# Feed forward of a conditional sequence block: up projections by seven products of quarters, in passes of 256 features

## The chip, the cores and the metric

One core of a Trainium2 chip runs the whole program in a single launch. The metric is device time in microseconds; three runs of the kernel before are shown, and beside them one profiled execution, from which all rows come. TensorE (PE) multiplies, VectorE (DVE) and ScalarE (ACT) work on its results, GpSimd (POOL) prepares weights, SyncE (SP) issues every DMA.

## The reference, cut to what matters

The input is two sequences of 2048 tokens with 512 features. Each sequence carries ids that pick a category, a language and an expert. Four residual layers follow one another:

```
x = x + x @ W0[cat] + b0[cat]
x = x + (x @ A[lang].T) @ B[lang].T + emb[lang]
x = x + w0 * ffn(x, Wi0[e], Wi1[e], Wo[e]) + w1 * ffn(x, sWi0, sWi1, sWo)
x = x + layernorm((gelu(x @ Wsoma + b) * gate(x)) @ Wout)
ffn(x, a, b, c) = (gelu(x @ a) * (x @ b)) @ c          # 512 -> 2048 -> 512
```

`w0` and `w1` are a softmax over a small gate that reads the first token's two feed forward results. `gate(x)` in the last layer holds two causal moving averages along the tokens. Everything is float32; nearly all the arithmetic is in the two feed forwards.

## The kernel before

The tokens are worked in four blocks of 1024 (`body`, the middle two in a loop), each in two halves of 512; features lie on the partitions, tokens along the free axis. A float32 product is three products of a split operand (`three`, L541 to L545): every operand has a high part, of the type fp32r, and a low part, the rest. So each weight and each activation needs a pair `_hi` and `_lo`.

The feed forward of a block (the expert's, then the shared one) runs over eight groups of 512 features, four each. In a group there are eight steps `s`, one for a half and 128 features. A step makes 12 products for the gate projection (`gate_products`) and 12 for the linear one (`linear_products`), each over four contraction tiles into a PSUM bank of its own, and 12 for the down projection (`down`), which adds into banks 0 to 3 over four steps. The down piece of a step stands behind the up products of the next step in TensorE's queue, so that GELU (ScalarE, L880), the product with the linear part (VectorE, L1203), the high part (ScalarE, L884) and the low part (VectorE, L1207) have the time of the next step. Every four steps `evacuate` (L1172) adds the four banks into `acc` in SBUF, and `token0` keeps the first token for the gate.

Weights come by DMA into `raw_a`, `raw_b`, `raw_c` (1 MB each, one set a group). GpSimd alone makes both parts of them (`split`: the high part by a multiplication with ones at L425, the low part by a subtraction at L429), quarter by quarter, as TensorE finishes with the quarter before (`refill`). In block 0 it also splits the last layer's weights (`part`), which go out to HBM as pairs and are loaded from there by every block.

The last layer's weights take the same three slots. Its two halves overlap on VectorE and ScalarE; near its end come, in TensorE's queue: output rows of half 0, the next block's category product for half 0 (`category`), the `temporal` product of half 1, the transposes `z2_rows(1)`, the output rows of half 1 and the next block's category product for half 1. VectorE does the layer norms of half 1 under that product; `z_rest` makes the low part of the next block's input.

All engines run from queues written out by hand, in order, with semaphores between them; nothing is reordered. The change and the steps of the prediction touch the feed forward on all engines, `category`, `z_tiles`, `z_parts`, `z_rest`, `u_part`, `u_rest`, the set-up of the second sequence's low-rank weights (`turned`, `codes`, `corrections`, `matrix_parts`), and SP's loads.

## Time and profile before

| | us |
|---|---|
| three runs, median (lowest, highest) | 2756.48 (2756.09, 2756.8) |
| the profiled execution's own time | 2757.23 |
| its span, first to last instruction | 2755.4 |
| TensorE busy, 11952 products | 2701.0 |
| VectorE busy | 1091.4 |
| GpSimd busy | 1001.9 |
| ScalarE busy | 607.7 |

The mean granted TensorE clock is 0.994 of full speed. Products overlap in TensorE's pipeline, so its busy time says only that it rarely stands; how fast it goes is read from the starts of successive products. In a row of the timeline the first number is the start within the span, the second the duration, and in square brackets stand the idle time of the engine ahead of it and what ended that. A group's line ends with its busy time, the mean duration of one in ns, and the idle time before the group's instructions.

### The profile page before, as it was taken

Reading aid. Unit: us, or ns where it says so; the run is one execution under the profiler, and the core shown is the slowest. Engines: PE = TensorE matmul, PEld = TensorE weight load, DVE = VectorE, ACT = ScalarE, POOL = GpSimd, SP = SyncE. Lnnn points to the kernel's source line nnn. Section 1 sums busy time; section 2 is a strip of 40 time slices with the busy share of each in tenths; the row PEclk is TensorE's granted clock in tenths of the full one; section 3 lists DMA queues with packets and bytes.
Section 4 is the critical chain, followed back from the end, with each engine's and each line's share of the span. In section 5 each row is a group of like instructions: output and inputs, shape, how many; then the busy total and the mean of one; then the engine's idle time right before and its main releaser. Section 6 shows DMA issues by size and latency. Waiting matters only on the chain. (4 is left out here: it accounts for less than half of the span.)

```text
span 2755.4 us, 31480 instructions
## 1 busy us (share of the span) xinstructions
PE 2701.0 (98%) x11952; PEld 2227.1 (81%) x11952; DVE 1091.4 (40%) x1566; ACT 607.7 (22%) x942; POOL 1001.9 (36%) x841
## 2 busy tenths in 40 slices
PE   6999999999999999999999999999999999999998
PEld 5888888887788888888878888888878888888886
DVE  5333222267622222236842223223674222222377
ACT  3111111134311111114331111111442111111142
POOL 4655554400444444440044444442005444444100
PEclk8999999999999999999999999999999999999999
DMA  6323221042311111103231111111322111111220
GB/s 216 108 104 102 103 84 46 0 138 108 107 61 46 46 46 46 46 16 122 107 124 47 46 46 46 46 46 35 137 102 94 47 46 46 46 46 46 62 92 31
DMA packets 112906, 198.23 MB, mean 72 GB/s; under 512 B 7286, under 2 KB 40566, under 8 KB 108470
## 3 DMA queue, kind: packets, MB, share of 16 engines
q1 hardware_dynamic: 112822, 197.11, 20.8%
q8 instruction: 52, 0.85, 0.1%
q14 instruction: 32, 0.26, 0.0%
HBM read 174.03 MB, written 23.07 MB: 72 GB/s over the span
## 5 line engine op out<-in xcount | busy, mean ns | idle before, releaser
L1203 DVE TENSOR_TENSOR prod<-ps,act 128x512 f32<-128x512 f32 x256 | 176.7, 690 | 1092.0 <-PE ps L545 987.3
L543 PE MATMUL ps<-z_hi,w_lo_a 128*128 128x512 f32 x1280 | 500.3, 391 | 9.8 <-DVE z_lo L1312 6.5
L544 PE MATMUL ps<-z_lo,w_hi_a 128*128 128x512 f32 x1280 | 499.0, 390 | 0.0
L545 PE MATMUL ps<-z_hi,w_hi_a 128*128 128x512 f32 x1280 | 498.6, 390 | 0.0
L545 PE MATMUL ps<-z_hi,w_hi_b 128*128 128x512 f32 x1152 | 448.3, 389 | 0.7 <-issue 0.7
L543 PE MATMUL ps<-z_hi,w_lo_b 128*128 128x512 f32 x1152 | 448.6, 389 | 0.0
L544 PE MATMUL ps<-z_lo,w_hi_b 128*128 128x512 f32 x1152 | 448.2, 389 | 0.0
L425 POOL TENSOR_TENSOR w_hi_a<-raw_a,ones_col 128x512 fp32r<-128x512 f32 x128 | 133.3, 1042 | 776.2 <-PE ps L545 763.2
L543 PE MATMUL ps<-p_hi,w_lo_c 128*128 128x512 f32 x1024 | 399.3, 390 | 0.0
L545 PE MATMUL ps<-p_hi,w_hi_c 128*128 128x512 f32 x1024 | 398.5, 389 | 0.0
L544 PE MATMUL ps<-p_lo,w_hi_c 128*128 128x512 f32 x1024 | 398.4, 389 | 0.0
L880 ACT ACTIVATE act<-ps 128x512 f32<-128x512 f32 x256 | 153.2, 598 | 940.7 <-PE ps L545 940.7
L884 ACT ACTIVATE p_hi<-prod 128x512 fp32r<-128x512 f32 x256 | 162.0, 633 | 795.9 <-DVE prod L1203 784.0
L1207 DVE TENSOR_TENSOR p_lo<-prod,p_hi 128x512 fp32r<-128x512 f32 x256 | 244.7, 956 | 205.1 <-ACT p_hi L884 205.1
L473 POOL TENSOR_TENSOR rstd<-mean_var,neg_half 128x1 f32<-128x1 f32 x32 | 17.6, 551 | 759.5 <-DVE mean_var L1338 759.5
L543 PEld LDWEIGHTS ps<-z_hi,w_lo_a 128*128 128x128 f32 x1280 | 240.7, 188 | 64.6 <-DVE z_lo L1312 7.7
L545 PEld LDWEIGHTS ps<-z_hi,w_hi_a 128*128 128x128 f32 x1280 | 240.8, 188 | 50.4
L544 PEld LDWEIGHTS ps<-z_lo,w_hi_a 128*128 128x128 f32 x1280 | 240.8, 188 | 49.7
L545 PEld LDWEIGHTS ps<-z_hi,w_hi_b 128*128 128x128 f32 x1152 | 216.2, 188 | 46.0 <-issue 1.1
L543 PEld LDWEIGHTS ps<-z_hi,w_lo_b 128*128 128x128 f32 x1152 | 216.2, 188 | 44.9
L544 PEld LDWEIGHTS ps<-z_lo,w_hi_b 128*128 128x128 f32 x1152 | 216.2, 188 | 44.7
L1172 DVE TENSOR_TENSOR acc<-ps,acc 128x512 f32<-128x512 f32 x256 | 165.9, 687 | 172.0 <-PE ps L545 172.0
(166 smaller groups left out, 3124.8 us busy)
## 6 DMA issues: line engine op xcount, KB each, us to landing
raw_b<-Wi_in SPq DMA_DIRECT2D x16, 1024.0 KB, 7.3
raw_a<-Wi_in SPq DMA_DIRECT2D x16, 1024.0 KB, 5.1
raw_c<-Wo_in SPq DMA_DIRECT2D x16, 1024.0 KB, 5.4
raw_a<-sWi_in SPq DMA_DIRECT2D x16, 1024.0 KB, 5.0
raw_b<-sWi_in SPq DMA_DIRECT2D x16, 1024.0 KB, 7.2
raw_c<-sWo_in SPq DMA_DIRECT2D x16, 1024.0 KB, 5.3
wide<-xT_in SPq DMA_DIRECT2D x8, 1024.0 KB, 5.7
wide<-g_in SPq DMA_DIRECT2D x4, 2048.0 KB, 9.5
```

What stands on the lines that cost most here:

```text
L425: ins = pool.tensor_tensor(part(w_hi, s), part(raw, s), ones, ALU.mult)
L473: pool.tensor_tensor(rstd[:, i % 2, :], mean_var[:, i % 2, 1:2], neg_half[:, :], ALU.pow).then_inc(rstd_ready, 1)
L543: pe.matmul(dst, w[1], v[0], start=first, stop=False)
L544: pe.matmul(dst, w[0], v[1], start=False, stop=False)
L545: return pe.matmul(dst, w[0], v[0], start=False, stop=last)
L880: act.activation(act2[:, s % 2, :], ps[:, H_BANK + s % 2, :], ACT.Gelu_apprx_tanh).then_inc(gelu_ready, 1)
L884: act.activation(p_hi[:, s % 2, :], prod[:, s % 2, :], ACT.Copy).then_inc(p_hi_ready, 1)
L1172: dve.tensor_tensor(dst, ps[:, O_BANK + m, :], src, ALU.add).then_inc(acc_done, 1)
L1203: dve.tensor_tensor(prod[:, s % 2, :], ps[:, L_BANK + s % 2, :], act2[:, s % 2, :], ALU.mult).then_inc(p_ready, 1)
L1207: dve.tensor_tensor(p_lo[:, s % 2, :], prod[:, s % 2, :], p_hi[:, s % 2, :].bitcast(F32), ALU.subtract).then_inc(p_lo_ready, 1)
```

## The change

The block's input is read as a matrix of 2 x 2 quarters: two halves of the tokens by two halves of the 512 features. A weight of 512 x 256 features is read as 2 x 2 quarters too. The product of two such matrices takes eight products of quarters; it is now formed from seven (Winograd's form of Strassen's scheme), for which sums of quarters are needed on both sides and sums of the products behind.

- Activations: four sums T1 to T4 per block, two contraction tiles each, and their parts (`combos`, 18 instructions on VectorE, 10 on ScalarE), once a block, at the end of the block before.
- Weights: four sums per pass on GpSimd (`combine`, 128x256 each), the high parts of all seven operands on ScalarE (`up_hi`, one instruction over 1792 columns), the low parts on GpSimd (`up_rest`, the same columns).
- Products: a pass is one projection over 256 features for both halves, seven products into four banks (`up`); three banks are used twice within a pass. ScalarE copies the first product to SBUF (`copy_first`), and VectorE forms the four results by seven additions from PSUM (`sums`), the four multiplications of gate and linear part follow within the second pass.
- Down: behind each pass stands one down piece of 24 products for one half (`down`), which starts and ends its own accumulation; every piece, 8 additions a quad, is added into `acc` (`emptied`), where before 8 additions served a group of 512 features.
- Order: 16 quads of two passes in a block, where there were 8 groups. At a quad's end four low parts (`low`) stand between VectorE's additions.
- Around it: the category product of half 1 moves ahead of the output rows of half 1 and shares banks 4 to 7 with them; `u` of half 1 goes into `p_hi`, `p_lo`; `z_rest` and `combos` of the next block stand ahead of the layer norms of half 1; the first pass of a block waits for these (`scaled_ready`). The second sequence's low-rank operands get buffers of their own and are loaded at the start. The gate's weights come in two halves. Weight loads are 512 KB for an up pass and 512 KB for a down quad; in block 0 each piece of the last layer's weights is split by ScalarE and GpSimd between the passes (`part_rest`).

```diff
+    def up_weight(s, which, q):
+        sp.dma_start(raw[s][:, 0:KT, :], t[("Wi0", "Wi1")[s]][which, bass.ds(q, 1), :, :].rearrange("a b p (s n) -> (a b p) s n", s=KT)).then_inc(raw_loaded[s], ONE_DMA)
...
+        def loads(q, which, first):
+            for s in range(2):
+                sp.wait_ge(up_split, passes + 2 * q - 1 + s)
+                up_weight(s, which, q - first)
+            sp.wait_ge(down_split, blk * NQ + q)
+            down_weight(which, q - first)
...
+    def combine(s, blk, q):
+        n = blk * PASSES + 2 * q + s
+        a11, a12, a22, a21, s1, s2, s4 = (raw[s][:, i, :] for i in range(PRODUCTS))
+        pool.wait_ge(raw_loaded[s], blk * (NQ * ONE_DMA) + q * ONE_DMA + ONE_DMA)
+        pool.tensor_tensor(s1, a21, a22, ALU.add).then_inc(combined, 1)
+        pool.tensor_tensor(a21, a11, a21, ALU.subtract).then_inc(combined, 1)
+        pool.wait_ge(combined, n * 4 + 1)
+        pool.tensor_tensor(s2, s1, a11, ALU.subtract).then_inc(combined, 1)
+        pool.wait_ge(combined, n * 4 + 3)
+        pool.tensor_tensor(s4, a12, s2, ALU.subtract).then_inc(combined, 1)
+    def up_rest(s, blk, q):
+        pool.wait_ge(up_hi_ready, blk * PASSES + 2 * q + s + 1)
+        pool.tensor_tensor(flat(w_lo[s])[:, 0:OPERANDS], raw[s][:, :, :].rearrange("p s n -> p (s n)"),
+                           flat(w_hi[s])[:, 0:OPERANDS].bitcast(F32), ALU.subtract).then_inc(up_split, 1)
...
+        def quad(q, side):
+            if not (isinstance(q, int) and q == NQ - 1):
+                combine(0, blk, q + 1)
+            down_rest(blk, q, side)
+            if isinstance(q, int) and q == NQ - 1:
+                return
+            up_rest(0, blk, q + 1)
+            combine(1, blk, q + 1)
+            if isinstance(blk, int) and blk == 0 and 1 <= q <= 2 * PRE:
+                part_rest(q - 1)
+            up_rest(1, blk, q + 1)
...
         if nxt:
             pool.wait_ge(temp_done, blk * (HV * KT) + HV * KT)
+            combine(0, blk + 1, 0)
+            up_rest(0, blk + 1, 0)
+            combine(1, blk + 1, 0)
...
+    X0, X1, X2, X3 = X_BANK
+    A11, A12, A22, S3, S1, S2, S4 = range(PRODUCTS)
+    def product(bank, s, operand, b):
+        for k in range(2):
+            w = (operands(w_hi[s], operand, k), operands(w_lo[s], operand, k))
+            mm = three(ps[:, bank, :], w, b(k), first=(k == 0), last=(k == 1))
+        mm.then_inc(up_done, 1)
+    def up(s, blk, q, first=False):
+        n = blk * PASSES + 2 * q + s
+        pe.wait_ge(up_split, n + 1)
+        if first:
+            pe.wait_ge(z_ready, blk * (HV * KT) + HV * KT)
+            if not (isinstance(blk, int) and blk == 0):
+                pe.wait_ge(scaled_ready, blk * (HV * TT))
+            pe.wait_ge(z_lo_ready, blk + 1)
+        else:
+            pe.wait_ge(sum_ready, n * SUMS - 2)
+        product(X0, s, A11, lambda k: zed(k, 0))
+        if first:
+            pe.wait_ge(t_lo_ready, blk * 10 + 5)
+        else:
+            pe.wait_ge(sum_ready, n * SUMS - 1)
+        product(X1, s, S2, lambda k: t_parts(T2, k))
+        if first:
+            pe.wait_ge(t_lo_ready, blk * 10 + 7)
+        else:
+            pe.wait_ge(sum_ready, n * SUMS)
+        product(X2, s, S3, lambda k: t_parts(T3, k))
+        product(X3, s, S1, lambda k: t_parts(T1, k))
+        pe.wait_ge(first_copied, n + 1)
+        product(X0, s, A12, lambda k: zed(2 + k, 0))
+        if first:
+            pe.wait_ge(t_lo_ready, blk * 10 + 8)
+        pe.wait_ge(sum_ready, n * SUMS + 1)
+        product(X1, s, A22, lambda k: t_parts(T4, k))
+        if first:
+            pe.wait_ge(t_lo_ready, blk * 10 + 10)
+        pe.wait_ge(sum_ready, n * SUMS + 2)
+        product(X2, s, S4, lambda k: zed(2 + k, 1))
...
+        def quad(q, side, first=False):
+            up(0, blk, q)
+            down(blk, q - 1, 0, 1 - side, results if first else emptied(2 * q - 2))
+            up(1, blk, q)
+            down(blk, q - 1, 1, 1 - side, emptied(2 * q - 1))
+        up(0, blk, 0, first=True)
+        up(1, blk, 0)
+        quad(1, 1, first=True)
+        quad(2, 0)
+        with pe.Fori(1, NQ // 2 - 1) as g:
+            quad(2 * g + 1, 1)
+            quad(2 * g + 2, 0)
+        last = NQ - 1
+        up(0, blk, last)
+        up(1, blk, last)
+        down(blk, last - 1, 0, 0, emptied(2 * last - 2), stop=False)
+        down(blk, last, 0, 1, no_wait, start=False)
+        down(blk, last - 1, 1, 0, emptied(2 * last - 1), stop=False)
...
         if nxt:
-            category(0, blk + 1, lambda m: pe.wait_ge(scaled_ready, blk * (HV * TT) + (m + 1)), range(SPLIT_AT))
+            category(0, blk + 1, lambda m: pe.wait_ge(scaled_ready, blk * (HV * TT) + (m + 1)))
         temporal(1)
         if nxt:
-            category(0, blk + 1, lambda m: pe.wait_ge(scaled_ready, blk * (HV * TT) + (m + 1)), range(SPLIT_AT, KT))
+            category(1, blk + 1, lambda m: pe.wait_ge(z_ready, per_tile + (HV * KT + m + 1)))
         z2_rows(1)
         out_rows(1)
-        if nxt:
-            category(1, blk + 1, lambda m: pe.wait_ge(result_ready, blk * (HV * TT) + (TT + m + 1)))
...
+    def up_hi(s, blk, q, free):
+        free()
+        act.wait_ge(combined, (blk * PASSES + 2 * q + s) * 4 + 4)
+        act.activation(flat(w_hi[s])[:, 0:OPERANDS], raw[s][:, :, :].rearrange("p s n -> p (s n)"), ACT.Copy).then_inc(up_hi_ready, 1)
...
+        def copy_first(s, q):
+            n = blk * PASSES + 2 * q + s
+            start = isinstance(q, int) and q == 0
+            if not (zero and start):
+                if s:
+                    act.wait_ge(p_ready, (blk * NQ + q) * 4)
+                else:
+                    act.wait_ge(p_lo_ready, (blk * NQ + q) * 4)
+            if s == 0 and start:
+                act.wait_ge(t_lo_ready, blk * 10 + 2)
+            act.wait_ge(up_done, n * PRODUCTS + 1)
+            act.activation((units[:, 0, :], act2[:, 2, :])[s], ps[:, X_BANK[0], :], ACT.Copy).then_inc(first_copied, 1)
+        def quad(q, side, tail=False):
+            start = isinstance(q, int) and q == 0
+            n, at = blk * PASSES + 2 * q, (blk * NQ + q) * 4
+            copy_first(0, q)
...
+            down_hi(blk, q, side, down_free)
+            act.wait_ge(sum_ready, n * SUMS + 3)
+            act.activation(units[:, 3, :], units[:, 3, :], ACT.Gelu_apprx_tanh).then_inc(gelu_ready, 1)
...
+            if not tail:
+                up_hi(0, blk, q + 1, pass_done(2 * q))
+            copy_first(1, q)
+            if zero and not start and isinstance(q, int) and q <= 2 * PRE:
+                act.wait_ge(part_loaded, q * ONE_DMA)
+                act.activation(part_hi_out.bitcast(F32R), part_raw, ACT.Copy).then_inc(part_hi, 1)
+            def high(i, tile_at, free):
+                if free is not None:
+                    act.wait_ge(out_done, downs + free)
+                act.wait_ge(p_ready, at + i)
+                act.activation(p_hi[:, tile_at, :], units[:, tile_at, :], ACT.Copy).then_inc(p_hi_ready, 1)
...
+            high(2, 0, early[0])
+            high(3, 2, early[1])
+            if not tail:
+                up_hi(1, blk, q + 1, pass_done(2 * q + 1))
...
+            high(4, 1, late[0])
+            high(4, 3, late[1])
...
+    def combos(blk):
+        def z(m, h):
+            return tile(acc[:, 1], m, h)
+        def new(j, k, a, b, after=None):
+            if after is not None:
+                dve.wait_ge(t_sum_ready, blk * 8 + after)
+            dve.tensor_tensor(t_sum(j, k), a, b, ALU.subtract).then_inc(t_sum_ready, 1)
+        def arrived(m):
+            dve.wait_ge(z_ready, blk * (HV * KT) + KT + m + 1)
+        count = [0]
+        def rest(value, parts):
+            count[0] += 1
+            dve.wait_ge(t_hi_ready, blk * 10 + count[0])
+            dve.tensor_tensor(parts[1], value, parts[0].bitcast(F32), ALU.subtract).then_inc(t_lo_ready, 1)
+        arrived(0)
+        new(T1, 0, z(0, 1), z(0, 0))
+        arrived(1)
+        new(T1, 1, z(1, 1), z(1, 0))
+        arrived(2)
+        new(T3, 0, z(2, 1), z(0, 1))
+        new(T2, 0, z(2, 1), t_sum(T1, 0), 2)
+        new(T4, 0, z(2, 0), t_sum(T2, 0), 4)
+        rest(t_sum(T1, 0), t_parts(T1, 0))
+        rest(t_sum(T1, 1), t_parts(T1, 1))
...
+        rest(t_sum(T4, 0), t_parts(T4, 0))
+        for j, k in ((T2, 0), (T2, 1), (T3, 0), (T3, 1), (T4, 1)):
+            rest(t_sum(j, k), t_parts(j, k))
+        for m in (2, 3):
+            rest(z(m, 1), (tile(z_hi, m, 1), tile(z_lo, m, 1)))
...
+        def sums(s, q):
+            n, at = blk * PASSES + 2 * q + s, (blk * NQ + q) * 4
+            u2, u3 = act2[:, 0, :], act2[:, 1, :]
+            def add(dst, bank, other, product, after=None):
+                if after is not None:
+                    dve.wait_ge(sum_ready, n * SUMS + after)
+                dve.wait_ge(up_done, n * PRODUCTS + product)
+                dve.tensor_tensor(dst, ps[:, bank, :], other, ALU.add).then_inc(sum_ready, 1)
+            def gated_up(i, order, value, after):
+                if after is not None:
+                    dve.wait_ge(sum_ready, n * SUMS + after)
+                dve.wait_ge(gelu_ready, at + order)
+                dve.tensor_tensor(units[:, i, :], value, units[:, i, :], ALU.mult).then_inc(p_ready, 1)
+            m1, other = (units[:, 0, :], act2[:, 2, :])[s], act2[:, 3, :]
+            dve.wait_ge(first_copied, n + 1)
+            add(u2, X[1], m1, 2)
+            add(u3, X[2], u2, 3, 1)
+            add((units[:, 3, :], other)[s], X[3], u3, 4, 2)
+            if s:
+                gated_up(3, 1, other, 3)
+            add(u2, X[3], u2, 4)
+            add(m1, X[0], m1, 5)
+            if s:
+                gated_up(0, 2, m1, 5)
+            add((units[:, 2, :], u3)[s], X[1], u3, 6)
+            if s:
+                gated_up(2, 3, u3, 6)
+            add((units[:, 1, :], u2)[s], X[2], u2, 7, 4)
+            if s:
+                gated_up(1, 4, u2, 7)
+        def low(q, order, i):
+            n = (blk * NQ + q) * 4 + order
+            dve.wait_ge(p_hi_ready, n)
+            dve.wait_ge(p_ready, (blk * NQ + q) * 4 + 4)
+            dve.tensor_tensor(p_lo[:, i, :], units[:, i, :], p_hi[:, i, :].bitcast(F32), ALU.subtract).then_inc(p_lo_ready, 1)
+        def emptied(ffn, out, h, m, first=False):
+            dve.wait_ge(out_done, blk * (NQ * HV * DOWNS) + out * DOWNS + (KT + m + 1))
+            dst = tile(acc[:, ffn], m, h)
+            src = tile(acc[:, 1], m, h) if first else dst
+            dve.tensor_tensor(dst, ps[:, O_BANK + m, :], src, ALU.add).then_inc(acc_done, 1)
...
+        def quad(ffn, q, first=False, gate=False):
+            sums(0, q)
+            token0(ffn, q - 1, first)
+            for m in range(KT):
+                emptied(ffn, 2 * q - 2, 0, m, first and ffn == 0)
+            sums(1, q)
+            low(q, 1, 0)
+            low(q, 2, 2)
+            for m in range(2):
+                emptied(ffn, 2 * q - 1, 1, m, first and ffn == 0)
+            low(q, 3, 1)
+            for m in range(2, KT):
+                emptied(ffn, 2 * q - 1, 1, m, first and ffn == 0)
+            low(q, 4, 3)
+        def feed_forward():
+            sums(0, 0)
+            sums(1, 0)
+            for order, i in ((1, 0), (2, 2), (3, 1), (4, 3)):
+                low(0, order, i)
+            quad(0, 1, first=True)
+            quad(0, 2)
+            with dve.Fori(1, QF // 2) as g:
+                quad(0, 2 * g + 1)
+                quad(0, 2 * g + 2)
...
-        for i in range(1, TT):
+            z_rest(blk + 1)
+            combos(blk + 1)
+        for i in range(TT):
             layer_norm(1, i)
```

## Rows read from the trace of the kernel before

**Rows 1.** Busy time by engine, share of the span, instructions.
```profile
PE 2701.0 (98%) x11952; PEld 2227.1 (81%) x11952; DVE 1091.4 (40%) x1566; ACT 607.7 (22%) x942; POOL 1001.9 (36%) x841
```
**Rows 2.** Costliest groups; line, engine, tiles, shape, count, busy, mean ns, idle before.
```profile
L543 PE MATMUL ps<-z_hi,w_lo_a 128*128 128x512 f32 x1280 | 500.3, 391 | 9.8 <-DVE z_lo L1312 6.5
```
**Rows 3.** Timeline of TensorE in a group's middle, 24 products apart.
```profile
562.42 0.39 PE L545 MATMUL ps<-p_hi,w_hi_c 128*128 128x512 f32 x1
...
567.86 0.39 PE L545 MATMUL ps<-z_hi,w_hi_a 128*128 128x512 f32 x1
```
**Rows 4.** Groups by shape, VectorE.
```profile
L1207 DVE TENSOR_TENSOR p_lo<-prod,p_hi 128x512 fp32r<-128x512 f32 x256 | 244.7, 956 | 205.1 <-ACT p_hi L884 205.1
...
L1172 DVE TENSOR_TENSOR acc<-ps,acc 128x512 f32<-128x512 f32 x256 | 165.9, 687 | 172.0 <-PE ps L545 172.0
...
L1099 DVE TENSOR_TENSOR z_lo<-acc,z_hi 128x2048 fp32r<-128x2048 f32 x8 | 23.0, 2870 | 0.0
...
L1271 DVE TENSOR_TENSOR p_lo<-act,p_hi 128x512 fp32r<-128x512 f32 x8 | 5.5, 692 | 18.8 <-ACT p_hi L940 18.8
```
**Rows 5.** Groups by shape, ScalarE.
```profile
L884 ACT ACTIVATE p_hi<-prod 128x512 fp32r<-128x512 f32 x256 | 162.0, 633 | 795.9 <-DVE prod L1203 784.0 <-PE ps L545 11.9
...
L832 ACT ACTIVATE z_hi<-acc 128x2048 fp32r<-128x2048 f32 x8 | 15.3, 1916 | 0.4
```
**Rows 6.** Groups by shape, GpSimd.
```profile
L429 POOL TENSOR_TENSOR w_lo_b<-raw_b,w_hi_b 128x512 fp32r<-128x512 f32 x128 | 165.6, 1294 | 1.3
...
L450 POOL TENSOR_TENSOR c_lo<-trace,c_hi 128x1024 fp32r<-128x1024 f32 x10 | 24.3, 2429 | 0.8
```
**Rows 7.** Timeline, ScalarE and VectorE, one step and an evacuation.
```profile
560.13 0.60 ACT L880 ACTIVATE act<-ps 128x512 f32<-128x512 f32 x1 [6.11 <-PE ps L545]
...
560.76 0.69 DVE L1203 TENSOR_TENSOR prod<-ps,act 128x512 f32<-128x512 f32 x1 [5.95 <-ACT act L880]
...
561.54 0.63 ACT L884 ACTIVATE p_hi<-prod 128x512 fp32r<-128x512 f32 x1 [0.82 <-PE ps L545]
...
562.28 0.69 DVE L1207 TENSOR_TENSOR p_lo<-prod,p_hi 128x512 fp32r<-128x512 f32 x1 [0.83 <-ACT p_hi L884]
...
562.96 2.48 DVE L1172 TENSOR_TENSOR acc<-ps,acc 128x512 f32<-128x512 f32 x4
```
**Rows 8.** Timeline, GpSimd and VectorE, block 0.
```profile
356.68 2.40 POOL L450 TENSOR_TENSOR c_lo<-trace,c_hi 128x1024 fp32r<-128x1024 f32 x1
...
357.72 1.90 DVE L1207 TENSOR_TENSOR p_lo<-prod,p_hi 128x512 fp32r<-128x512 f32 x1 [0.83 <-ACT p_hi L884]
```
**Rows 9.** Timeline, end of block 0, VectorE and TensorE.
```profile
689.62 0.69 DVE L1333 BATCH_NORM_STATS2 stat<-ps 128x6 f32<-128x512 f32 x1
...
692.20 0.69 DVE L1333 BATCH_NORM_STATS2 stat<-ps 128x6 f32<-128x512 f32 x1
...
718.48 1.94 PE L779 MATMUL ps<-ident,acc 128*128 128x128 f32 x16 [0.93 <-ACT act L983]
...
719.96 0.69 DVE L1325 SCALAR_TENSOR_TENSOR c_lo<-acc,c_hi 128x512 fp32r<-128x512 f32 x1 [0.23 <-ACT c_hi L990]
```
**Rows 10.** Busy us by stretch: PE, PEld, DVE, ACT, POOL; PEclk, DMA, GB/s.
```profile
56.00:62.00 6.00, 0.07 (x1) 0.10 (x1) 5.75 (x8) 1.35 (x3) 4.81 (x4) 0.65 0.00 0
62.00:68.00 6.00, 6.00 (x14) 4.75 (x15) 0.00 (x0) 0.57 (x1) 0.47 (x1) 0.50 0.97 345
...
700.00:720.00 20.00, 17.55 (x84) 14.15 (x83) 10.30 (x17) 10.37 (x18) 0.00 (x0) 1.00 0.33 105
```
**Rows 11.** Timeline: a wait in the set-up, feed forward's first product, the product behind it.
```profile
39.91 1.99 DVE L1053 CAST a_w<-a_raw 128x64 fp32r<-128x64 f32 x3 [7.87 <-DMA b_raw<-bT_in]
...
67.19 0.63 PE L543 MATMUL ps<-z_hi,w_lo_a 128*128 128x512 f32 x1
...
592.11 0.47 PE L543 MATMUL ps<-z_hi,w_lo_a 128*128 128x512 f32 x1
```
**Rows 12.** DMA issues by line: count, size, us to landing.
```profile
trace<-L3T_in SPq DMA_DIRECT2D x10, 512.0 KB, 6.2
```

824 lines of the change are left out of this document (388 added, 436 removed).

## Prediction

> **What bounds the kernel now.** I read the busy shares first: TensorE works through 98% of the span [rows 1]. The costliest groups [rows 2] say on what: all are 128x512 products in the three-part form, each recorded at 0.39 us although they overlap. Their true pace comes from the order of time [rows 3]: 24 product starts lie between 562.42 and 567.86, so one costs 5.44 / 24 = 0.2267 us. The feed forward of block 0 runs from 67.19 to 592.11 [rows 11], 524.9 us, and its 2304 products (8 groups x 8 steps x 36) make 2304 x 0.2267 = 522.3. So TensorE's count of products is the time there, and every product taken away is worth 0.2267 us for as long as nothing else becomes late. The sum is made against the profiled execution, 2757.23 us with a span of 2755.4; the median of the three runs, 2756.48, is 0.03% below it.
>
> **What goes.** A pass (256 features of one up projection, both halves) has 7 products of quarters x 2 contraction tiles x 3 = 42 instructions in place of 48. There are 32 passes in each of 4 blocks: 768 instructions fewer, of 11952. 768 x 0.2267 = 174.1 us. The down projection keeps its 768 per block.
>
> **What comes, on the path of one quad** (256 features, both projections: 2 x 42 + 48 = 132 products, 29.92 us on TensorE). Count from the start of `up(0, q)`; one product of quarters takes 6 x 0.2267 = 1.36, a down piece of 24 takes 5.44. So up 0 to 9.52, down 9.52 to 14.96, up 14.96 to 24.48, down 24.48 to 29.92. A result is read about 0.2 us after its last product's slot. Hops between engines are 0.03 to 0.11 us [rows 7]: ScalarE 560.13+0.60, VectorE at 560.76; VectorE ends 561.45, ScalarE at 561.54; ScalarE ends 562.17, VectorE at 562.28. I take 0.1 for one VectorE instruction that needs the one before it too.
>
> VectorE now adds in order: 14 additions from PSUM, 4 multiplications, 4 remainders, 8 additions into `acc`. Additions from PSUM take 0.69 and come 0.60 to 0.62 apart when nothing is waited for, four in 2.48 [rows 4, 7]. An instruction with both inputs in SBUF takes 0.69 when GpSimd is still (L1271, 0.692) and 0.96 on average in the feed forward (L1207) [rows 4]. It is idle until the first down piece ends (visible 15.16), then `token0` and four `emptied` bring it to 17.85. From there `sums(1, q)` follows TensorE: third addition 20.65 to 21.33 (its product is visible at 20.60), multiplication to 22.1, additions 4 and 5 to 23.3, multiplication to 24.1, addition 6 to 24.7, third multiplication to M = 25.5.
>
> What is late next is the way from M to the next quad's fifth product, which reuses bank 5. That one waits for `copy_first` on ScalarE, and `copy_first` for all four remainders `low`. ScalarE: `high` 0.63 [rows 5], then `up_hi` on 1792 columns, by the line through 512 (0.633) and 2048 (1.916) 1.70 us. So GpSimd's `up_rest(1)` is released at M+2.5. Its 1792 columns, by the line through 512 (1.29) and 1024 (2.40) [rows 6, 8], cost 4.07 us. VectorE starts its second `low` at M+2.13, ahead of it. The third `low` meets `up_rest`. What that means is seen in rows 8: a GpSimd subtraction ran 356.68 to 359.08; `p_lo`, started at 357.72, took 1.90 instead of 0.69, so it waited for the end of the other. Hence third `low` M+6.85, two `emptied`, fourth `low` ends M+9.6 (a piece of `combine` is in front of it), copy 0.6, product at M+10.35 = 35.85, against 29.92+5.44 = 35.36. A wait of **0.5 us a quad**, 14 quads x 4 blocks: **+28**. Bounds: 0 if GpSimd and VectorE pass each other, 2.6 if the second `low` also comes second: 0 to +146. I take 0.5, nearest to rows 8.
>
> The longest wait for GpSimd in rows 8 is 1.3 us; 4.07 is longer than any the trace shows. The Trainium skill (page "SBUF — State Buffer", section "SBUF: two separate sides") says the port pair that the two engines share is held for a whole instruction and the other engine is blocked entirely. By that rule the long `up_rest` costs its full length, as summed above; with waits no longer than those of rows 8 the 28 would be 0.
>
> **Block 0's ten `part_rest`.** They stand on GpSimd between `combine(1)` and `up_rest(1)`, 2.40 us each [rows 6, 8], about 20.1 to 22.5, on the first multiplication: 1.1 us later, ten times: **+11** (0 to +25).
>
> **Start of a block.** No down piece lies between the first passes, and none of VectorE's work is behind. M falls at about 21, the fourth `low` ends M+9, the copy lets product 5 of `up(0, 1)` go near 30.8 instead of 24.5: +6.3. After a wait of that size TensorE runs at half clock: in 56:62 it stood still, in 62:68 the granted clock was 0.50, the lower of its two levels (1.2 GHz), and 14 products took 6.0 us [rows 10], so some 13 products x 0.2 = 2.7 us more. 9.0 x 4 = **+36** (4 to 12 each).
>
> **Between blocks (3 times).** Today the output rows start after a wait, at 718.48 [rows 9], and the next block's second low-rank product covers the layer norms. Afterwards that product stands ahead of the output rows, and `up(0)` waits for all eight `scaled_ready`. VectorE by rows 9 (last `u_rest` at 719.96 to 720.65): `z_rest` 2.3 to 2.9 (L1099) [rows 4] to 723.0; GpSimd's `up_rest(0)` holds to 727.1; 18 instructions of `combos`, four of them behind pieces of `combine`, to 741.6; four layer norms at 2.58 each, 689.62 to 692.20 [rows 9], the last scaled after 1.75, to 751.1. TensorE, free from 717.2 (718.48 less the 0.93 shown idle and the last product's overlap): 48 products 10.9, transposes 2.2, 48 products 10.9, ready at 741.3. Wait 9.8, half clock 2.7, less the 1.3 that it waits there now: 11.2 x 3 = **+34** (4 to 14 each; 4 if `combos` meets no GpSimd work).
>
> **What is moved.** The high parts go from GpSimd to ScalarE: two `up_hi` 1.70, `down_hi` 1.06, two copies, four `gelu` 0.60, four `high` 0.63, 10.6 us of 29.9; all but the second `up_hi` stand beside products. SP asks for a raw half (512 KB) when the `up_rest` that frees it ends, at about 17 and 32 of the quad, and `combine` reads it 15 us later; a load of this size lands in 6.2 [rows 12]. In block 0 SP first waits for each `part_rest` and its stores, so that half comes at about 33, as `combine(0)` is due, and TensorE needs its result only 12 us on. I cost these at nothing; if a load came 10 us later than that, each microsecond more would be lost once a quad.
>
> **Tail and set-up.** At the tail the gate's softmax and the first `z2` chain have 1.4 us of products behind them, before 5.4: 3 us of waits instead of 2: **+4** (0 to 20). Set-up: the second row's operands have buffers of their own, so the 7.87 us wait for their load goes, at 39.91 [rows 11], and the chain behind it ends some 5 earlier (the product work between takes back the rest); but product 2 of the first pass waits for 13 `combos` at 0.65, then the half clock again: **-1** (-6 to +5). DMA stays hidden: raw weights land 20 us ahead of use.
>
> **Sum:** -174.1 + 28 + 11 + 36 + 34 + 4 - 1 = -62.1, 2757.2 - 62.1 = **2695 us**, by the runs' median a ratio of 0.978.
>
> **Rivals.** (A) The second `low` loses its race against `up_rest(1)`. The margin is 0.37 us; once M's multiplication is later against `high` by that much, both remaining pairs stand behind GpSimd and the quad waits 2.6 instead of 0.5: +2.1 x 56 = +118, **2813, slower**. For it: rows 4's 0.96 shows such meetings are common now. Against: the order by the numbers above. Already at a wait of 1.6 a quad the gain is gone. (B) The engines pass each other: no wait in the quad, none from `part_rest`, starts of 5 and borders of 6: -28 - 11 - 16 - 15 = -70, **2625**. For it: VectorE's additions from PSUM are not held by GpSimd, 2.48 for four [rows 7], and 22 of its 30 instructions are of that kind. Against: rows 8. (C) The short wait of each quad lowers the clock: 2.7 x 56 = +151, **2846**. Against: in 700:720, with waits of about a microsecond, the granted clock was 1.00 [rows 10, 9].
>
> **How the numbers follow.** Forecast 0.58, own range 2655 to 2735 (wait of 0 to 1 a quad, and half the bounds of the rest); B 0.25; A 0.12; C 0.05. The range holds the forecast and B with their bounds, 0.83, so 2605 to 2760. This kernel can be told from no change by 0.2%, 5.5 us. Faster: forecast and B, less a share at their upper edge: 0.82; same 0.03; slower, A and C, 0.15.
>
> **What would show it.** TensorE has 11184 instructions. In the middle of a block quads are 30.4 us apart: 29.9 speaks for B, 32.5 for A. The third `low` is long, about 4 us, the other three near 0.7, and the fifth product of `up(0)` waits for `copy_first`. Behind the last output rows there is a wait of about 10 us, ended by a layer norm, with granted clock 0.5 after it. The forecast is wrong if products no longer come 0.2267 apart, or if TensorE waits at another product than the fifth.

## The result and the profile after

The changed kernel takes 2673.76 us (median), the kernel before 2756.44 in the runs beside it: a ratio of 0.970, 95% interval 0.968 to 0.971. One of the changed kernel's four runs took 4284.64 us, at a granted clock of 0.56; the ratio and its interval go by the other three, whose median is 2672.40. The forecast was 2695, inside a range of 2605 to 2760. The profiled execution took 2672.4 us, 84.8 less than the profiled one of before, where -62.1 was forecast.

The page of the changed kernel first: its span, the busy time of each engine as in [rows 1], and the granted clock in 40 slices, in tenths.

```profile
span 2670.6 us, 33393 instructions
...
PE 2554.1 (96%) x11184; PEld 2088.0 (78%) x11184; DVE 1954.5 (73%) x2789; ACT 966.2 (36%) x1304; POOL 1169.8 (44%) x767
...
PEclk9999999999999999999989999999999999999999
```

TensorE has 768 products fewer and works through 96% of the span, no longer 98%: it now waits somewhere. The view of its waits in the changed kernel, grouped by what ended them (total us, times, longest), says where:

```profile
PE ps L523 <- DVE act L1540: 30.7, 3, 10.4
PE ps L523 <- ACT units L922: 28.9, 16, 5.4
...
PE ps L523 <- DVE c_lo L1221: 6.0, 1, 6.0
```

L1540 is the layer norm (three borders between blocks), L922 `copy_first` (starts of blocks and the quads), L1221 `combos` (the second product of the whole feed forward). A view of waits shows only long ones; the short ones have to be read from product starts. The timeline of the changed kernel, one quad in the middle of block 1, all engines in order of time:

```profile
901.94 0.39 PE L523 MATMUL ps<-z_hi,w_lo_a 128*128 128x512 f32 x1
...
929.29 1.30 DVE L1335 TENSOR_TENSOR p_lo<-units,p_hi 128x512 fp32r<-128x512 f32 x2
...
930.10 4.40 POOL L453 TENSOR_TENSOR w_lo_b<-raw_b,w_hi_b 128x1792 fp32r<-128x1792 f32 x1 [8.18 <-ACT w_hi_b L854]
...
930.50 1.28 DVE L1342 TENSOR_TENSOR acc<-ps,acc 128x512 f32<-128x512 f32 x2
...
931.70 3.35 DVE L1335 TENSOR_TENSOR p_lo<-units,p_hi 128x512 fp32r<-128x512 f32 x1
...
932.12 0.39 PE L523 MATMUL ps<-z_hi,w_lo_a 128*128 128x512 f32 x1
...
934.46 1.19 POOL L443 TENSOR_TENSOR raw_a<-raw_a 128x256 f32<-128x256 f32 x1
...
934.98 1.27 DVE L1342 TENSOR_TENSOR acc<-ps,acc 128x512 f32<-128x512 f32 x2
...
936.17 0.73 DVE L1335 TENSOR_TENSOR p_lo<-units,p_hi 128x512 fp32r<-128x512 f32 x1
...
937.09 0.60 ACT L922 ACTIVATE units<-ps 128x512 f32<-128x512 f32 x1 [4.13 <-DVE p_lo L1335]
...
937.74 0.50 PE L523 MATMUL ps<-z_hi,w_lo_a 128*128 128x512 f32 x1
```

The two rows of TensorE 30.18 us apart (901.94, 932.12) are the first products of two quads; 132 products at the old pace make 29.92. The two first `low` take 1.30 together, GpSimd starts `up_rest(1)` behind their start, and the third `low` takes 3.35 where 0.69 is its own time: it ends 0.55 behind GpSimd's end at 934.50. The two additions `emptied` between them read PSUM and run at 0.64 each beside GpSimd. The fourth `low` ends at 936.90, `copy_first` follows, and the fifth product of `up(0)` starts at 937.74, 5.62 behind the first in place of 5.44.

The border between blocks 0 and 1, first VectorE and TensorE in the timeline of the changed kernel, then its table of stretches (busy us of PE, PEld, DVE, ACT, POOL, then the granted clock), the last of them behind the wait at the start of block 1:

```profile
711.58 0.74 DVE L1540 SCALAR_TENSOR_TENSOR act<-ps,mean_var,gamma 128x512 f32<-128x512 f32 x1
...
719.33 0.74 DVE L1540 SCALAR_TENSOR_TENSOR act<-ps,mean_var,gamma 128x512 f32<-128x512 f32 x1
720.31 0.79 PE L523 MATMUL ps<-z_hi,w_lo_a 128*128 128x512 f32 x1 [9.96 <-DVE act L1540]
```

```profile
710.00:720.00 10.00, 0.35 (x2) 0.00 (x0) 9.17 (x20) 1.70 (x1) 2.16 (x4) 0.66 0.21 79
720.00:724.00 4.00, 3.69 (x10) 2.94 (x11) 0.81 (x2) 0.73 (x2) 4.00 (x2) 0.56 0.29 81
724.00:726.00 2.00, 2.00 (x10) 1.63 (x9) 0.69 (x1) 1.98 (x2) 0.01 (x1) 1.00 0.81 260
...
752.00:755.00 3.00, 2.66 (x6) 2.18 (x7) 2.34 (x4) 1.47 (x3) 2.92 (x4) 0.50 0.21 86
```

The chain is the one that the prediction added up (`z_rest` 2.83, the first of `combos` 4.21 beside `up_rest(0)`): four layer norms stand 2.58 apart behind `combos`; the last one's `scaled` lets TensorE go, and its first products run at about half clock (0.56 over four us, 1.00 from 724 on). At the start of the block, behind a wait of 5.4 us, the clock is 0.50 again.

The starts of TensorE's passes close the account. The feed forward of block 0 runs from 54.50 to 561.42, of block 1 from 720.31 to 1220.84, against 67.19 to 592.11 before [rows 11]. By such differences, a term of the prediction beside each:

| term | predicted | measured | how measured |
|---|---|---|---|
| 768 products | -174.1 | -174.1 | quads without a wait are 29.92 us apart, as before |
| waits in the quads | +28 | +17.4 | 6.5 each in blocks 1 and 2, 3.2 in block 3, 1.2 in block 0: some 8 in small waits where VectorE loops, 4 in two quads, 5 in the last whole quads of the blocks |
| ten `part_rest` | +11 | +5.7 | ten quads take 304.89, ten times 29.92 is 299.2; six of them are in VectorE's loop, and 1.2 of the 5.7 is the loop's |
| starts of blocks | +36 | +30.7 | 7.8, 8.5, 7.5, 6.8 |
| borders | +34 | +30.5 | last stage +8.4, +7.0, +8.7; half clock 1.6, 2.7, 2.1 |
| tails | +4 | +8.8 | last quad with the gate, over its products: 18.9, before 10.1 |
| set-up | -1 | -3.5 | first product 12.7 earlier; product 2 and half clock +9.2 |
| stage behind the last block | 0 | -0.3 | |
| sum | -62.1 | -84.8 | |

### The profile page after: what moved, and what is told of

Read it like the earlier page. It is cut to its first block and busy times, and to the rows that moved or that the text cites. A ratio compares the mean times of both kernels' runs of the same rounds, so it can differ in the third digit from the quotient of the medians.

```text
span 2670.6 us, 33393 instructions
## 1 busy us (share of the span) xinstructions
PE 2554.1 (96%) x11184; PEld 2088.0 (78%) x11184; DVE 1954.5 (73%) x2789; ACT 966.2 (36%) x1304; POOL 1169.8 (44%) x767
## 5 line engine op out<-in xcount | busy, mean ns | idle before, releaser
L1305 DVE TENSOR_TENSOR act<-ps,act 128x512 f32<-128x512 f32 x576 | 389.8, 686 | 116.9 <-PE ps L525 96.9
L453 POOL TENSOR_TENSOR w_lo_b<-raw_b,w_hi_b 128x1792 fp32r<-128x1792 f32 x64 | 277.4, 4335 | 441.7 <-ACT w_hi_b L854 441.7
L523 PE MATMUL ps<-z_hi,w_lo_a 128*128 128x512 f32 x768 | 310.8, 405 | 77.3 <-DVE act L1540 30.7
L453 POOL TENSOR_TENSOR w_lo_a<-raw_a,w_hi_a 128x1792 fp32r<-128x1792 f32 x64 | 260.6, 4073 | 247.0 <-ACT w_hi_a L854 247.0
L1335 DVE TENSOR_TENSOR p_lo<-units,p_hi 128x512 fp32r<-128x512 f32 x256 | 339.4, 1347 | 26.5 <-ACT p_hi L957 20.2
L524 PE MATMUL ps<-z_lo,w_hi_a 128*128 128x512 f32 x768 | 303.2, 395 | 0.0
L525 PE MATMUL ps<-z_hi,w_hi_a 128*128 128x512 f32 x768 | 302.8, 394 | 0.0
L525 PE MATMUL ps<-z_hi,w_hi_b 128*128 128x512 f32 x640 | 249.2, 389 | 0.0
L523 PE MATMUL ps<-z_hi,w_lo_b 128*128 128x512 f32 x640 | 249.2, 389 | 0.0
L524 PE MATMUL ps<-z_lo,w_hi_b 128*128 128x512 f32 x640 | 249.2, 389 | 0.0
L525 PEld LDWEIGHTS ps<-p_hi,w_hi_c 128*128 128x128 f32 x1024 | 192.3, 188 | 39.9
```

The costliest lines, as they stand in the source:

```text
L453: pool.tensor_tensor(flat(w_lo[s])[:, 0:OPERANDS], raw[s][:, :, :].rearrange("p s n -> p (s n)"), flat(w_hi[s])[:, 0:OPERANDS].bitcast(F32 ...
L523: pe.matmul(dst, w[1], v[0], start=first, stop=False)
L524: pe.matmul(dst, w[0], v[1], start=False, stop=False)
L525: return pe.matmul(dst, w[0], v[0], start=False, stop=last)
L1305: dve.tensor_tensor(dst, ps[:, bank, :], other, ALU.add).then_inc(sum_ready, 1)
L1335: dve.tensor_tensor(p_lo[:, i, :], units[:, i, :], p_hi[:, i, :].bitcast(F32), ALU.subtract).then_inc(p_lo_ready, 1)
```

## Experiments

Beside the products saved, time was lost in four places: in the quads, in the ten quads with a `part_rest`, at the starts of blocks and at the borders between them. The theory for the quads is a hold: a GpSimd instruction keeps a VectorE instruction with both inputs in SBUF from running until GpSimd's ends. Rivals: VectorE is simply late with its own work, or the loops cost it.

**One `low` in place of four.** `copy_first` overwrites a tile that only the first `low` reads.

```diff
-                            act.wait_ge(p_lo_ready, (blk * NQ + q) * 4)
+                            act.wait_ge(p_lo_ready, (blk * NQ + q) * 4 - 3)
```

> ScalarE's copy of the first product waits for the first remainder `low` of the quad before alone, the only one that reads its target; nothing else is changed. Theory (the fifth product waits through the copy for the fourth `low`): the waits of 0.2 to 0.6 us a quad go, quads stand 29.9 us apart in every block (now 30.2 in blocks 1 and 2, 30.35 to 30.6 in block 0), about -20; at the start of a block the wait moves from the fifth product to the sixth, whose bank VectorE empties behind the fourth `low`, and falls from 5.4 to about 4, -1.4 x 4; about 2648 in all. Rival (VectorE as a whole is late: the additions of the next quad stand behind the fourth `low` anyway, so the wait moves to the sixth product at its full size): quads stay at 30.2, not under 2665.

Measured 2654.71, ratio 0.964 (0.962 to 0.965). Quads are 29.92 apart in all blocks but for one in each of blocks 1 and 2 (30.4) and the last whole quad of each (31.1 to 31.4, as before). At the start of a block the wait is at the sixth product, ended by VectorE's first addition; the timeline in block 1, and the stretches behind this wait in block 1 and behind its like in block 2, read:

```profile
743.36 0.50 PE L523 MATMUL ps<-t_hi,w_lo_a 128*128 128x512 f32 x1 [3.55 <-DVE act L1305]
```

```profile
743.00:749.00 6.00, 5.64 (x25) 4.66 (x26) 4.08 (x7) 3.46 (x5) 4.11 (x4) 1.00 0.17 58
...
1397.10:1400.40 3.30, 3.27 (x8) 2.60 (x9) 2.89 (x5) 1.10 (x2) 3.22 (x3) 0.50 0.12 48
```

So the chain to the fifth product was what spaced the quads, and its last link was a wait for more than was needed. The four starts gained 2.3, 3.9, 1.3 and 1.3. In block 1, where 1.4 was expected, the wait is 1.8 shorter, and the granted clock behind it was 1.00 where it had been 0.50. Behind the other three, waits of 3.3 to 3.6, it was 0.50 still.

**`up_rest(1)` in pieces.** Same bytes, seven instructions.

```diff
-                    up_rest(1, blk, q + 1)
+                    up_rest_pieces(blk, q + 1)
...
+                for i in range(PRODUCTS):
+                    at = slice(i * PAIR, (i + 1) * PAIR)
+                    piece = pool.tensor_tensor(flat(w_lo[1])[:, at], raw[1][:, i, :], flat(w_hi[1])[:, at].bitcast(F32), ALU.subtract)
+                piece.then_inc(up_split, 1)
```

> GpSimd's long subtraction of the second up projection's operands (1792 columns, 4.4 us beside VectorE) is cut into seven of 256 columns, by the profile 0.74 each, 5.2 in all. Theory (the third `low` waits for the end of the whole GpSimd instruction): the third `low` falls from 3.35 to 1.5 at most, the chain to the fifth product is 2 us shorter, quads 29.9 us apart, about -20, and the wait at the start of a block falls from 5.4 to about 3.4, -8: about 2646. Rival (the third `low` is late for another reason, ScalarE's copy ahead of it, or GpSimd holds VectorE over several instructions that follow each other): the third `low` stays above 3 us and the time within 5 us of 2674.

Measured 2629.71, ratio 0.954 (0.953 to 0.956). The timeline of this kernel, the four `low` of a quad and GpSimd's pieces (one row for all seven):

```profile
907.18 1.30 DVE L1343 TENSOR_TENSOR p_lo<-units,p_hi 128x512 fp32r<-128x512 f32 x2
...
908.00 6.18 POOL L461 TENSOR_TENSOR w_lo_b<-raw_b,w_hi_b 128x256 fp32r<-128x256 f32 x7 [8.19 <-ACT w_hi_b L862]
...
909.59 0.74 DVE L1343 TENSOR_TENSOR p_lo<-units,p_hi 128x512 fp32r<-128x512 f32 x1
...
911.45 0.73 DVE L1343 TENSOR_TENSOR p_lo<-units,p_hi 128x512 fp32r<-128x512 f32 x1
```

The third `low` is back at 0.74; now GpSimd waits between its pieces, 6.18 for what takes 4.91 where VectorE only adds from PSUM beside it (the first pass of block 1 in the kernel with all three edits, below). Quads are 29.92 apart everywhere, the starts of blocks cost 2.0 to 2.8 in place of 6.8 to 8.5, the whole quad ahead of a tail 1.0 to 1.4 less. That 2646 was expected and 2629.71 came is mostly these starts: with their waits at 1.7 to 2.2 the granted clock stayed at 1.00 behind them, so they gained 21 us together and not 8. GpSimd has more instructions and more busy time (1230.6 us) and the kernel is 44 us faster: its total was never the point, the length of one instruction was.

**`up_rest(1)` twice.** The subtraction is done once more, to the same place, ahead of the real one.

```diff
+                    pool.tensor_tensor(flat(w_lo[1])[:, 0:OPERANDS], raw[1][:, :, :].rearrange("p s n -> p (s n)"),
+                                       flat(w_hi[1])[:, 0:OPERANDS].bitcast(F32), ALU.subtract).then_inc(again, 1)
                     up_rest(1, blk, q + 1)
```

> GpSimd's long subtraction of the second up projection's operands is done twice in each quad, 4.1 to 4.4 us more on an engine that has some 8 us to spare there. Theory (held for one whole instruction, and the waiting engine is let in between two): the third `low` goes in between the two and stays at about 3.4, the fourth, two additions later, waits for the rest of the second, some 2 us: quads about 32.2 apart, +110, about 2785. Stronger form (VectorE gets in only when GpSimd rests): third `low` 7.7, quads 34.4, +240, about 2910. Rival (GpSimd does not hold VectorE; the third `low` is long for another reason): quads stay at 30.2, 2674.

Measured 2917.29, ratio 1.059 (1.056 to 1.061), slower than before the change. The timeline of this kernel, with a wait at the fifth product first, and the stretch behind that wait (granted clock third from the end):

```profile
1061.29 0.79 PE L527 MATMUL ps<-z_hi,w_lo_a 128*128 128x512 f32 x1 [2.54 <-ACT units L926]
...
1085.31 4.40 POOL L491 TENSOR_TENSOR w_lo_b<-raw_b,w_hi_b 128x1792 fp32r<-128x1792 f32 x1 [8.17 <-ACT w_hi_b L858]
...
1086.90 3.35 DVE L1339 TENSOR_TENSOR p_lo<-units,p_hi 128x512 fp32r<-128x512 f32 x1
...
1089.87 4.29 POOL L453 TENSOR_TENSOR w_lo_b<-raw_b,w_hi_b 128x1792 fp32r<-128x1792 f32 x1 [0.16 <-POOL w_lo_b L491]
...
1091.38 3.33 DVE L1339 TENSOR_TENSOR p_lo<-units,p_hi 128x512 fp32r<-128x512 f32 x1
```

```profile
1061.00:1064.00 3.00, 2.71 (x6) 2.15 (x7) 2.38 (x4) 1.46 (x3) 2.92 (x5) 0.50 0.51 171
```

The order is the first theory's: the third `low` is let in between the two (3.35), the fourth waits for the second (3.33). The time is that of the stronger form, which is not what happened. Most of the 132 us over the first theory's 2785 is the clock: TensorE waits 2.2 to 2.9 us a quad at the fifth product, and the 3 us behind it run at 0.50, some 1.5 us more in nearly all of 60 quads. The wait itself is some 0.5 a quad longer than that theory had it. Most quads take 34.0 to 34.7 us. That is rival C's mechanism, at a wait some five times the one forecast for the quad.

**One bank, one layer norm.** At the border product X0 waits for the first `scaled_ready`, X1 for the second, and so on.

```diff
-                        pe.wait_ge(scaled_ready, blk * (HV * TT))
+                        pe.wait_ge(scaled_ready, blk * (HV * TT) - 3)
...
+                    free(1)
```

> At the border between blocks each of the first four products waits for the one layer norm that reads its own PSUM bank, in place of all for all four. Theory (the border's wait of 10.4 us is ended by the fourth layer norm alone): the first product starts three layer norms of 2.58 us, 7.7 us, earlier, the fourth as late as the fourth norm allows, so three products of 1.36 us are out of the way: -4.1 at each of 3 borders, about 2661, and the clock behind it as slow as before. Rival (VectorE's additions behind the layer norms set the pace of the first pass anyway, or the stop and go holds the clock low for longer): the gain is under 2 us a border, 2668 or more.

Measured 2662.91, ratio 0.966 (0.965 to 0.968): -10.9 from 2673.76, or -9.5 from 2672.40, where -12 was expected. The first product starts at 712.84 in place of 720.31 and the pass stops and goes behind it, up to 720.51, so 7.5 us of earlier start end as some 3 at the start of the third quad. From the end of a block's feed forward to the next block's third quad the three borders are 3.5, 3.4 and 1.1 shorter, where 4.1 each was expected.

**VectorE's loops written out.**

```diff
-            with dve.Fori(1, NBLK - 1) as blk:
+            for blk in range(1, NBLK - 1):
```

and so for the two loops over pairs of quads.

> VectorE's loops over blocks and over pairs of quads are written out, so that its waits stand against constants; its instructions and their order are the same. In the changed kernel quads stand 30.2 us apart where VectorE loops and 29.9 where it does not (the end of blocks 0 and 3), and VectorE's dependent additions follow each other by 0.81 and by 0.72 us. Theory (the loops' work on registers makes each of these steps 0.09 us longer, and these steps lie in the chain to the fifth product): quads 29.9 in blocks 1 to 3, 30.1 to 30.3 in block 0's first half, -11, and perhaps 2 us less in each of blocks 1 and 2, where the second `low` comes behind GpSimd once: about 2661. Rival (the loop is not the cause; the two halves of a block differ in their transfers): quads stay at 30.2, 2674 within 4.

Measured 2661.29, ratio 0.966 (0.964 to 0.967): -12.5 from 2673.76, or -11.1 from 2672.40. The timeline of the changed kernel, two dependent additions where VectorE loops (block 1) and two where it doesn't (end of block 0):

```profile
430.49 0.69 DVE L1305 TENSOR_TENSOR act<-ps,units 128x512 f32<-128x512 f32 x1 [0.66 <-ACT units L922]
431.22 0.69 DVE L1305 TENSOR_TENSOR act<-ps,act 128x512 f32<-128x512 f32 x1
...
907.58 0.69 DVE L1305 TENSOR_TENSOR act<-ps,units 128x512 f32<-128x512 f32 x1 [0.86 <-PE ps L525]
908.39 0.69 DVE L1305 TENSOR_TENSOR act<-ps,act 128x512 f32<-128x512 f32 x1
```

0.81 in the loop against 0.73 from start to start; with the loops written out it is 0.72 or 0.73 in every whole quad. Quads are then 29.92 to 29.98 apart in blocks 1 to 3, but for the last whole one of each block (31.1) and one of block 2 (31.55), in which the second `low` lost its race; in the changed kernel that had come in blocks 1 and 2. In block 0 those with a `part_rest` come to 30.34 to 30.39, not under 30.3 as expected, so of the 0.65 that some of them had over 29.92, 0.45 is `part_rest`'s and 0.2 the loops'.

**Pieces and one `low`.**

> Both edits at once: GpSimd's long subtraction in seven pieces, and ScalarE's copy of the first product behind the first `low` alone. With the pieces quads stood 29.92 us apart already, so nothing is left there. Theory (what is left at the start of a block, waits of 2.1 us at the fifth product, ended by the copy, goes on to the sixth, 1.36 us later): 1 to 2.1 us less at each of 4 starts, about 2624. Rival (the additions of VectorE set the start whatever the copy does): 2630 within 3. Slower than 2635 would speak against both.

Measured 2623.51, ratio 0.952 (0.950 to 0.953): 6.2 less than with the pieces alone, 1.4 less at each start of a block (30.57 for the first whole quad of block 0, 31.95 with the pieces alone), as the theory had it.

**The border**, on top of the pieces. ScalarE empties the banks of the last four rows; two layer norms move behind the first pass's additions. GpSimd's `up_rest(1)` for the first pass moves between their powers (`inverse_std`), in pieces, and VectorE's loop over blocks is written out, so what comes is the sum of these.

```diff
+                    for i in range(TT):
+                        act.wait_ge(ln_in_done, blk * (HV * TT) + TT + i + 1)
+                        act.activation(act2[:, i, :], ps[:, ROW_BANK[1][i], :], ACT.Copy).then_inc(row_copied, 1)
...
                     sums(0, 0)
+                    if not (isinstance(blk, int) and blk == 0):
+                        for i in range(2, TT):
+                            layer_norm(1, i, blk - 1, True)
                     sums(1, 0)
```

> On top of the seven pieces: ScalarE copies the last four output rows out of PSUM as they arrive, so that the next block's first products wait for that copy and not for the layer norms; VectorE does two layer norms ahead of the first pass's additions and two behind them; GpSimd does the first pass's long subtraction between their powers, in pieces; VectorE's loop over blocks is written out. Theory (the wait of 10.4 us at the border, and the 2.2 us at half clock behind it, come only from the banks that the layer norms hold): both go, -12 at each of 3 borders, about 2593. Rival (VectorE is behind by the same amount, and the wait appears again at the sixth product or at the start of the second quad): less than -5 a border, 2615 or more.

> All three edits: pieces, one `low`, rows copied out of PSUM. If each takes away its own wait the gains add: about 2593 less 6, some 2587. If the starts of the blocks are set by VectorE's work behind the border, the one `low` adds nothing and the time is that of the version without it, within 3 us.

Measured 2631.12, ratio 0.955 (0.953 to 0.956), and with the one `low` as well 2630.62, 0.954 (0.953 to 0.956): no gain over 2629.71, and a loss against 2623.51. The first product did start at once (697.56 in the second of them), but the wait came back one pass later, as long as before. The timeline of the kernel with all three edits, GpSimd, ScalarE and TensorE:

```profile
719.36 0.72 POOL L443 TENSOR_TENSOR raw_a<-raw_a 128x256 f32<-128x256 f32 x1 [6.25 <-DMA raw_a<-Wi_in]
...
722.27 1.70 ACT L874 ACTIVATE w_hi_a<-raw_a 128x1792 fp32r<-128x1792 f32 x1 [13.57 <-POOL raw_a L448]
...
724.51 0.80 PE L534 MATMUL ps<-z_hi,w_lo_b 128*128 128x512 f32 x1 [10.96 <-ACT act L944]
```

Read upward: the fifth product of the second pass waits for ScalarE's copy; that stands behind `up_hi`; that waits for `combine`, and `combine` for a load. SP's queue holds the stores of the last rows ahead of this load, and these stores wait for layer norms that now come later. The copy also waits for the results of those rows (713.9 here), since they lie in a buffer that it writes; behind the load that was not what came last. Neither theory nor rival named this queue.

**The load ahead of the stores, and other places for the last two rows.**

```diff
+                    sp.wait_ge(up_split, passes + 1)
+                    up_weight(0, mine, 1)
+                    for i in range(2, TT):
+                        store_row(row0, j0, blk - 1, 1, i)
```

> As the version with all three edits, with two things changed that held its second pass: the last two rows are copied into the places of their results and no longer into a buffer that ScalarE's copy in the second pass needs, and SP asks for the next raw half of the first up projection ahead of the stores of these two rows, not behind them. In the version before the wait of 11.4 us stood at the fifth product of the second pass, behind ScalarE's `up_hi` and a load that came late because SP waited for the last layer norms. Theory (this queue and this buffer were the only reasons): the wait goes, the half clock behind it too, some 12 us at each of 3 borders against the version with pieces and one `low` (2623.5): about 2588. Rival (VectorE has 13 layer norm and addition steps more than the first two passes can cover): a wait of 3 to 6 us appears at the second quad's sixth product, 2600 to 2612.

Measured 2610.80, ratio 0.947 (0.946 to 0.949): 12.7 less than 2623.51, where some 36 were expected. The load is early now, but the same product waits 4.7 us, for a copy behind `up_hi` behind `combine`, and `combine` stands in GpSimd's queue behind the powers of the last two layer norms. What the queue and what the buffer gave was not taken apart. So in the next kernel `combine(0, 1)` moves ahead of these powers:

> As the version before, and GpSimd makes the sums of weights for the second quad's first operands (`combine(0, 1)`) ahead of the last two layer norms' powers, not behind them. In the version before a wait of 5.1 us, with 2.6 us at half clock behind it, stood at the fifth product of the second pass: ScalarE's copy behind `up_hi`, behind `combine`, behind powers that GpSimd can take only when VectorE has its layer norms done. Theory (this place in GpSimd's order is what is left): -7 at each of 3 borders, about 2590. Rival (the layer norms, now 1.4 us later, put the wait on VectorE's additions of the second pass): under -3 a border, 2601 or more.

Measured 2610.63, ratio 0.947 (0.946 to 0.948): nothing. The wait of 4.7 is 0.6 at the first border (1.3 at the second), and a new one of 3.7 stands at the first product of the second quad, ended by VectorE's additions, as the rival had it; ahead of these, in the timeline of this kernel, a multiplication was held:

```profile
717.80 4.01 POOL L465 TENSOR_TENSOR w_lo_a<-raw_a,w_hi_a 128x1792 fp32r<-128x1792 f32 x1
...
718.37 3.99 DVE L1349 TENSOR_TENSOR units<-act,units 128x512 f32<-128x512 f32 x1
...
723.61 0.63 PE L547 MATMUL ps<-z_hi,w_lo_a 128*128 128x512 f32 x1 [3.66 <-DVE act L1343]
```

What held it is the other long subtraction, `up_rest(0)` (L465), which is cut into pieces too in the last version:

> As the version before, and GpSimd's long subtraction of the first up projection's operands is cut into seven pieces too. In the version before, this instruction held VectorE's first multiplication of a block's second pass for 3.99 us, and TensorE then waited 4.05 us at the second quad's first product; at the border it held three of VectorE's subtractions for 4.4 us. Theory (held for one whole instruction): the multiplication falls to 1.5 at most, the 4 us wait goes and VectorE comes 3 us earlier out of the border, -4 to -6 at each of 3 borders, about 2596; quads stay at 29.92. Rival (VectorE's own work is the bound there): -1 a border at most, 2608 or more.

Measured 2611.18, ratio 0.947 (0.946 to 0.949): nothing again. The multiplication is free, and TensorE waits as long, 4.3, for the subtraction that was cut; the timeline of this kernel:

```profile
716.19 0.72 DVE L1349 TENSOR_TENSOR units<-act,units 128x512 f32<-128x512 f32 x1
...
722.06 0.79 PE L547 MATMUL ps<-z_hi,w_lo_a 128*128 128x512 f32 x1 [4.26 <-POOL w_lo_a L473]
```

Four edits, and the wait at the border has moved from VectorE to SP's load, to GpSimd's powers, to VectorE, to GpSimd's subtraction. What is left there, 8.5 to 11 us over the products of the first two quads, may have no single owner: the second quad's operands pass through GpSimd and ScalarE, its banks through VectorE, and each of them stood in the chain of one of these kernels. Whether an order exists in which it goes is open.

**`part_rest` behind `up_rest(1)`**, in the changed kernel otherwise as it was.

```diff
-                    if isinstance(blk, int) and blk == 0 and 1 <= q <= 2 * PRE:
-                        part_rest(q - 1)
                     up_rest(1, blk, q + 1)
+                    if isinstance(blk, int) and blk == 0 and 1 <= q <= 2 * PRE:
+                        part_rest(q - 1)
```

> The changed kernel with GpSimd's `part_rest` of block 0 behind the long subtraction of the second up projection and no longer in front of it. Theory (ten times it held VectorE's first multiplication, 1.22 us in place of 0.69): the multiplication is back at 0.69, block 0's quads with a part fall from 30.35 to 30.6 to what the other quads have, 30.2 where VectorE loops and 29.92 where not, -4 in all, 2670. Rival (`part_rest` then stands in front of `combine` and of `down_rest` and makes the next quad late): block 0's quads stay or grow, 2674 or more.

Measured 2694.60, ratio 0.978 (0.976 to 0.979): 21 us slower than the changed kernel, where -4 was expected: the rival's side (2674 or more). The timeline of this kernel, GpSimd and VectorE:

```profile
154.35 2.83 POOL L465 TENSOR_TENSOR wide<-wide 128x1024 f32<-128x1024 f32 x1
...
156.05 1.68 DVE L1335 TENSOR_TENSOR p_lo<-units,p_hi 128x512 fp32r<-128x512 f32 x1
...
168.15 0.73 POOL L443 TENSOR_TENSOR raw_a<-raw_a 128x256 f32<-128x256 f32 x1 [10.97 <-DMA raw_a<-Wi_in]
```

Two things went wrong. Behind `up_rest(1)` the instruction meets the fourth `low` (1.68 in place of 0.73), on which the fifth product waits. And SP waits for `part_rest` and its stores before it asks for the next raw half, as the prediction's part on what is moved had said, so GpSimd now stands 11 us for a load. Ten quads take 327.6 us, 28.4 over ten times 29.92, in place of 5.7. How much of it is the `low` and how much the load was not taken apart, and so the 0.45 of a `part_rest` rests on the comparison of quads with and without it.

## Why the prediction was right, and where its sizes were off

**Right in kind.** The place of the main losses was named: the third `low`, the fifth product, the start, the border, `part_rest`. The price of a product, 0.2267, held: with the waits out, 132 products take 29.92 to the hundredth. The order of `low`, `up_rest`, `emptied`, `low`, copy, fifth product is the one worked out. The hold was longer than any wait of [rows 8], 2.66 us against 1.2, and lasted until GpSimd's instruction ended. By the Trainium skill's page "SBUF — State Buffer" (section "SBUF: two separate sides") the engine that comes second is blocked until the other's instruction ends. This trace agrees, and so do the runs with the pieces (0.74) and with the doubled subtraction (3.35 and 3.33).

**The quad, 0.5 forecast, 0.27 measured where VectorE loops and next to none where it doesn't, but for the last whole quad of a block, 1.2 to 1.5.** The step that failed is the fourth `low`: the sum put a piece of `combine` ahead of it, 0.75. In the trace GpSimd waits (`combine`'s piece takes 1.19 there, 0.74 elsewhere) and the `low` runs at 0.73. Against that, the third `low` ends M+7.3 and not M+6.85 (M is the end of the third multiplication): `up_rest(1)`, which starts beside the second `low`, took 4.40, not 4.07, and the `low` ended 0.55 behind it, as the one of [rows 8] ended 0.54 behind, where the sum had 0.28. So the two errors worked against each other, and that the small wait came out within a quarter of a microsecond is in part luck. Less than half of the quads' 17.4 is this wait; the rest is the two lost races and the last whole quads. Without the loops' extra step the chain ends where TensorE just doesn't wait; 0.08 more on each dependent step of a loop puts it on the other side. The prediction took one hop, 0.1, for all blocks, read in block 0 alone.

**`part_rest`, 1.1 forecast, 0.45 measured.** The multiplication that it holds begins later against it than worked out and waits 0.53; in the timeline of the changed kernel, block 0:

```profile
293.24 2.41 POOL L465 TENSOR_TENSOR wide<-wide 128x1024 f32<-128x1024 f32 x1
...
294.97 1.22 DVE L1311 TENSOR_TENSOR units<-act,units 128x512 f32<-128x512 f32 x1
```

**Starts.** The waits are 5.0 to 5.4 where 6.3 was worked out; the fourth `low` ends M+8.3 in block 1 and not M+9. Here a piece of `combine` did hold it (it takes 1.21), and the M+9 was a slip: M+9.6 less the two additions that a start lacks is M+8.4. The half clock cost 1.7 to 3.0, with 2.7 forecast. **Borders.** 10.0 to 10.4 of wait against 9.8. **Set-up** came out within its bounds because two larger halves met: the first product starts 12.7 earlier, where some 5 was worked out, and the wait and the half clock at the second give 9.2 back. **Tails** are the only term that came out larger, 2.2 a block against 1: the wait for the softmax and the first `z2` chain is 1.6 to 1.75 ahead of the soma products, but the same hold is in the last quad, which the prediction left out, and went with the pieces (last quad 44.52 to 44.68 in place of 45.12 to 45.95).

**Rivals.** A happened, once in block 1 and once in block 2: `up_rest(1)` started ahead of the second `low`; the timeline of the changed kernel, VectorE's row for both of the first two:

```profile
807.11 5.15 DVE L1335 TENSOR_TENSOR p_lo<-units,p_hi 128x512 fp32r<-128x512 f32 x2
...
807.55 4.15 POOL L453 TENSOR_TENSOR w_lo_b<-raw_b,w_hi_b 128x1792 fp32r<-128x1792 f32 x1 [8.19 <-ACT w_hi_b L854]
```

It cost 2.0 us over the products of that quad (31.94), where A had 2.6, and it came in 2 quads of 56. B asked for engines that pass each other, and they don't; the kernel with the hold cut short comes near its price, 2629.71 against 2625, but by other terms: the starts cost 2.0 to 2.8 where B had 5, the borders still waited 10 where B's whole cost of one was 6. C's clock fell behind waits of 2.2 to 2.9 us in every quad, not behind 0.27.
